# Carry rows by a one-hot product, and batch norm with the second gate as one stage, in a graph network block

## The diff under test

The right layer product, x times W_r with its bias, is computed in the maximum stage, over XT in place, and the weights are loaded and turned there. In the same stage a one-hot matrix of carry runs is built for every tile, ahead of the loop. In the combining stage the carry rows are no longer stored and gathered: TensorE forms those of a whole group in PSUM from the one-hot matrix and the carry rows, split into a high and a low fp32r part. Only the left product is left there, in halves of a group (448 columns), added on VectorE, and the batch norm statistics are taken there as the groups come out. Batch norm's scaling, turning back and adding, and the normalization and gate, are one stage that goes group by group.

```diff
+        bn6 = sb("bn6", [P, KF, NSC, 6])
...
+        hot = sb("carry_onehot", [P, NT, P], F32R, c=comb)
+        NHG, HB = NP // GW, 4
         with ExitStack() as c:
...
             ix = sb("max_gather_index", [P, NB, T], I32, c=c)
...
+
+            @block.tensor
+            def _(pe):
+                pe.wait_ge(s_mrf, 1)
+                for n, w in enumerate(quads):
+                    if n >= 2:
+                        pe.wait_ge(s_hot, n - 1)
+                    for t in range(w.start, w.stop):
+                        m = nc.tensor.matmul(cb[n % 2][:, t - w.start, :], mrf[:, t:t + 1].broadcast_to([P, P]), ident[:, :],
+                                             start=True, stop=True)
+                    m.then_inc(s_mrb, 1)
...
+                for n in range(NHG):
+                    if n >= 2:
+                        pe.wait_ge(s_rx, n - 1)
+                    for o in range(KF):
+                        for k in range(KF):
+                            m = nc.tensor.matmul(rb[n % 2][:, o, 0:GW], wt[:, 1, k, o * P:(o + 1) * P],
+                                                 XT[:, k, n * GW:(n + 1) * GW], start=(k == 0), stop=(k == KF - 1))
+                    m.then_inc(s_rp, 1)
...
+                for n in range(NHG):
+                    act.wait_ge(s_rp, n + 1)
+                    for o in range(KF):
+                        m = nc.scalar.activation(XT[:, o, n * GW:(n + 1) * GW], rb[n % 2][:, o, 0:GW], ACT.Identity,
+                                                 bias=bl[:, o:o + 1])
+                    m.then_inc(s_rx, 1)
...
+                for s, w_ in enumerate((a["L1_gnn_W_l"], a["L1_gnn_W_r"])):
+                    sp.dma_start(wn[:, s], w_.rearrange("(o p) i -> p o i", p=P)).then_inc(s_wl, 16)
+                with nc.allow_non_contiguous_dma(reason="256 values"):
+                    sp.dma_start(bl[:, :], a["L1_gnn_b_l"].rearrange("(k p) -> p k", p=P)).then_inc(s_wl, 16)
...
+                nc.vector.tensor_copy(mrf[:, :], max_run[:, :]).then_inc(s_mrf, 1)
+                for n, w in enumerate(quads):
+                    dve.wait_ge(s_mrb, n + 1)
+                    nc.vector.tensor_scalar(hot[:, w, :], cb[n % 2][:, 0:w.stop - w.start, :], node[:, 0:1], None,
+                                            ALU.is_equal).then_inc(s_hot, 1)
+                dve.wait_ge(s_hot, len(quads))
...
+        NM = 3
...
+            crow = sb("mcrow_parts", [P, 2, F], F32R, c=c)
+            ox, ge = sb("ox", [P, 2, TU, F], c=c), sb("mge", [P, NM, TU, F], c=c)
+            agt = sb("agt", [P, 2, KF, TU * P], c=c)
+            tb = [ps(f"agg_turned{b}", [P, 512], c) for b in range(2)]
+            ob = ps("layer", [P, KF, 512], c)
+            cp = ps("carry", [P, TU, F], c)
...
+            @block.gpsimd
+            def _(pool):
+                for t in range(NT):
+                    g, j = t // TU, t % TU
+                    if g >= NM and j == 0:
+                        pool.wait_ge(s_at, (g - NM + 1) * TU)
+                        alone(pool)
+                    pool.indirect_dma_start(ge[:, g % NM, j, :], None, max_tab,
+                                            bass.IndirectOffsetOnAxis(max_end[:, t:t + 1], 0)).then_inc(s_sg[g % NM], 16)
...
+                def carry(g):
+                    if g:
+                        pe.wait_ge(s_ag, g)
+                    for j in range(TU):
+                        for n in range(2):
+                            m = nc.tensor.matmul(cp[:, j, :], hot[:, g * TU + j, :], crow[:, n, :], start=(n == 0 and j % 2 == 0),
+                                                 stop=(n == 1 and (j % 2 == 1 or j == TU - 1)))
+                    m.then_inc(s_cp, 1)
+                def turn(t):
+                    pe.wait_ge(s_ag, t // TU + 1)
+                    if t >= 2:
+                        pe.wait_ge(s_as, t - 1)
+                    for k in range(KF):
+                        m = nc.tensor.transpose(tb[t % 2][:, k * P:(k + 1) * P], ge[:, t // TU % NM, t % TU, k * P:(k + 1) * P],
+                                                ident[:, :])
+                    m.then_inc(s_at, 1)
+                def products(g):
+                    pe.wait_ge(s_as, (g + 1) * TU)
+                    for n in range(2):
+                        if g or n:
+                            pe.wait_ge(s_la, 2 * g + n)
+                        for o in range(KF):
+                            for k in range(KF):
+                                m = nc.tensor.matmul(ob[:, o, 0:GW], wt[:, 0, k, o * P:(o + 1) * P],
+                                                     agt[:, g % 2, k, n * GW:(n + 1) * GW], start=(k == 0), stop=(k == KF - 1))
+                        m.then_inc(s_lp, 1)
+                carry(0)
+                for g in range(NG):
+                    for t in range(g * TU, (g + 1) * TU):
+                        turn(t)
+                    if g + 1 < NG:
+                        carry(g + 1)
+                    products(g)
+
+            @block.scalar
+            def _(act):
+                def relu(g):
+                    for n in range(2):
+                        cols = slice((2 * g + n) * GW, (2 * g + n + 1) * GW)
+                        act.wait_ge(s_la, 2 * g + n + 1)
+                        nc.scalar.activation(XT[:, :, cols], XT[:, :, cols], ACT.Relu).then_inc(s_lo, 1)
+                for t in range(NT):
+                    g, j = t // TU, t % TU
+                    act.wait_ge(s_at, t + 1)
+                    if g >= 2 and j == 0:
+                        act.wait_ge(s_lp, 2 * (g - 1))
+                    nc.scalar.activation(agt[:, g % 2, :, j * P:(j + 1) * P], tb[t % 2][:, 0:F].rearrange("p (k n) -> p k n", k=KF),
+                                         ACT.Copy).then_inc(s_as, 1)
+                    if j == TU - 1:
+                        relu(g)
...
-                nc.vector.tensor_copy(crow[:, :], bk[:, 0:F]).then_inc(s_mc, 1)
+                nc.vector.tensor_copy(crow[:, 0, :], tb[1][:, 0:F]).then_inc(s_mc, 1)
+                dve.wait_ge(s_mc, 5)
+                nc.vector.tensor_tensor(crow[:, 1, :], tb[1][:, 0:F], crow[:, 0, :].bitcast(F32), ALU.subtract).then_inc(s_mc, 1)
+                def add(g):
+                    for n in range(2):
+                        cols = slice((2 * g + n) * GW, (2 * g + n + 1) * GW)
+                        dve.wait_ge(s_lp, 2 * g + n + 1)
+                        nc.vector.tensor_tensor(XT[:, :, cols], XT[:, :, cols], ob[:, :, 0:GW], ALU.add).then_inc(s_la, 1)
+                chunks = lambda g: (g + 1) * TU * P // SC
+                def stats(g):
+                    dve.wait_ge(s_lo, 2 * g + 2)
+                    for n in range(chunks(g - 1), min(chunks(g), NSC)):
+                        for k in range(KF):
+                            v(nc.vector.bn_stats(bn6[:, k, n, :], XT[:, k, n * SC:(n + 1) * SC]))
+                for g in range(NG):
+                    b = g % NM
+                    dve.wait_ge(s_ow[g % 2], 16 * (g // 2 + 1))
+                    dve.wait_ge(s_sg[b], 16 * TU * (g // NM + 1))
+                    nc.vector.tensor_tensor(ge[:, b], ge[:, b], ox[:, g % 2], ALU.max).then_inc(s_om, 1)
+                    dve.wait_ge(s_om, g + 1)
+                    dve.wait_ge(s_cp, g + 1)
+                    nc.vector.tensor_tensor(ge[:, b], ge[:, b], cp[:, :, :], ALU.max).then_inc(s_ag, 1)
+                    if g:
+                        add(g - 1)
+                        stats(g - 1)
+                add(NG - 1)
+                stats(NG - 1)
                 v.wait()
                 total["v"] = v.n
...
-            @block.sync
-            def _(sp):
-                sp.wait_ge(s_mc, 5)
-                store(sp, max_carry[0:P, :], crow[:, :])
-                sp.wait_ge(stored, total["stored"])
...
-                        for buf, ix, tab in ((ge, ie, max_tab), (gc, ic, max_carry)):
-                            pool.indirect_dma_start(buf[:, b, j, :], None, tab,
-                                                    bass.IndirectOffsetOnAxis(ix[:, b, j:j + 1], 0)).then_inc(s_sg[b], 16)
...
-                    v(nc.vector.tensor_tensor(ge[:, b], ge[:, b], gc[:, b], ALU.max))
-                    v.wait()
-                    nc.vector.tensor_tensor(ge[:, b], ge[:, b], ox[:, b], ALU.max).then_inc(s_ag, 1)
...
-                                nc.tensor.matmul(ob[q][:, o * P:(o + 1) * P], wt[:, 0, k, o * P:(o + 1) * P], ags[:, q, k, :],
-                                                 start=(k == 0), stop=False)
-                            for k in range(KF):
-                                m = nc.tensor.matmul(ob[q][:, o * P:(o + 1) * P], wt[:, 1, k, o * P:(o + 1) * P],
-                                                     XT[:, k, bass.ds(t * P, P)], start=False, stop=(k == KF - 1))
-                        m.then_inc(s_lp, 1)
...
-        gated("gate1", 8, a["L1_ffn_Wr"], None, keep=(mean1, rstd1), more=zero_slots)
...
```

(165 more changed lines are left out.)

256 lines of the change are left out of this document (69 added, 187 removed).

## The program it belongs to

```python
def _layernorm(x, axis=-1, eps=1e-05):
    m = jnp.mean(x, axis=axis, keepdims=True)
    v = jnp.var(x, axis=axis, keepdims=True)
    return (x - m) / jnp.sqrt(v + eps)
...
        xp = jax.nn.relu(x @ W_proj.T + b_proj)
        agg = jax.ops.segment_max(xp[src], dst, num_segments=n)
        out = agg @ W_l.T + b_l + x @ W_r.T
        out = jax.nn.relu(out)
        mean = jnp.mean(out, axis=0)
        var = jnp.var(out, axis=0)
        out = (out - mean) * jax.lax.rsqrt(var + BN_EPS) * gamma + beta
...
        rw = jax.nn.softmax(x @ Wr, axis=-1)
        topw, topi = jax.lax.top_k(rw, K)
...
    x = x + _L1_gnn_ref(_layernorm(x, axis=-1), edge_index, L1_gnn_W_proj, L1_gnn_b_proj, L1_gnn_W_l, L1_gnn_b_l, L1_gnn_W_r, L1_gnn_gamma, L1_gnn_beta)
    x = x + _L1_ffn_ref(_layernorm(x, axis=-1)[None], L1_ffn_Wr, ...)[0]
```

## Where the time went without the edit

| what | value |
|---|---|
| median of 3 runs | 4588.51 us (4587.76 to 4595.93) |
| time of the profiled execution | 4589.98 us |
| its span | 4588.3 us |
| PE / DVE / ACT / POOL busy, share of the span | 66% / 62% / 31% / 51% |
| L1588, running maxima: first and last start | 2179.9 and 3164.4 us |
| L2044, first instruction behind the gate stage | 3509.7 us |

### Profiler output for the unedited kernel

The page is one execution under the profiler, slowest core; times in us unless marked ns, Lnnn a source line. Parts: engine busy times, 40 slices in busy tenths (PEclk is TensorE's granted clock), DMA queues, the critical chain, the costliest instruction groups (busy, mean ns, idle before and its releaser), DMA issues. The chain is left out here.

```text
span 4588.3 us, 68770 instructions
## 1 busy us (share of the span) xinstructions
PE 3017.3 (66%) x14965; PEld 2166.8 (47%) x14966; DVE 2837.4 (62%) x5013; ACT 1412.0 (31%) x3833; POOL 2331.9 (51%) x2672
## 2 busy tenths in 40 slices
PE   4789999999974579985000000000749889999988
PEld 2345555555542265553000000000737579999966
DVE  5889999999974742326444444443143338888843
ACT  1523333333320032222000000000343148888841
POOL 1377777777745500000777777775700643333354
PEclk8989999999986768988555555555866999999999
DMA  4767777777764400002666666665412248887753
GB/s 127 257 192 232 233 233 234 233 233 234 233 207 129 116 6 0 0 0 68 206 203 206 213 206 206 212 206 169 124 43 113 75 153 237 236 237 237 237 158 105
DMA packets 542423, 774.29 MB, mean 169 GB/s; under 512 B 66644, under 2 KB 439661, under 8 KB 542363
## 3 DMA queue, kind: packets, MB, share of 16 engines
q1 hardware_dynamic: 437003, 472.20, 31.8%
q0 software_dynamic: 105360, 301.40, 22.2%
HBM read 486.33 MB, written 287.05 MB: 169 GB/s over the span
## 5 line engine op out<-in xcount | busy, mean ns | idle before, releaser
L830 POOL DMA_INDIRECT xl<-xl_tab,gather_index x832 | 822.8, 989 | 263.2 <-issue 204.9
L1566 POOL DMA_INDIRECT mb<-xp_tab,max_gather_index x784 | 749.8, 956 | 240.5 <-issue 220.5
L1609 PE MATMUL ft<-ident,last_max 128*128 128x128 f32 x2 | 0.7, 431 | 1006.4 <-PEq L1535 1006.4
L800 PE MATMUL segment_sum<-xl,same 128*128 128x260 f32 x1664 | 469.0, 405 | 28.3 <-ACT state L868 10.8
L1609 PEld LDWEIGHTS ft<-ident,last_max 128*128 128x128 f32 x2 | 0.3, 206 | 1006.8 <-issue 1006.8
L768 PE MATMUL zp<-xl,ident 128*128 128x512 f32 x832 | 439.6, 610 | 18.4 <-DVE q L917 10.2
L2224 PE MATMUL eh<-xt,ew_split 128*128 128x256 f32 x2736 | 397.5, 281 | 8.0 <-DVE xt L2300 8.0
L2338 POOL CAST ew_split<-ew_raw 128x256 fp32r<-128x256 f32 x458 | 211.1, 461 | 373.4 <-DVE ew_split L2296 226.4
L2209 PE MATMUL ey<-ew_split,eh_split 128*128 128x256 f32 x2736 | 394.5, 280 | 0.2 <-DVE eh_split L2314 0.2
L771 PE MATMUL zp<-xr_hi,onehot 128*128 x832 | 385.0, 484 | 0.0
L1588 DVE SCALAR_TENSOR_TENSOR mb<-mb,keep 128x256 f32<-128x256 f32 x672 | 326.6, 486 | 90.2
(11 more groups left out here) (435 smaller groups left out, 6454.9 us busy)
## 6 DMA issues: line engine op xcount, KB each, us to landing
soft_tab<-state SPq DMA_DIRECT2D x208, 528.0 KB
max_tab<-mb SPq DMA_DIRECT2D x112, 896.0 KB
ew_raw<-in_L_ffn_W1p SPq DMA_DIRECT2D x228, 256.0 KB, 4.9
ew_raw<-in_L_ffn_W2p SPq DMA_DIRECT2D x114, 256.0 KB, 5.0
ew_raw<-in_L_ffn_W2p SPq DMA_DIRECT2D x57, 512.0 KB, 6.3
dlb<-dl_tab SPq DMA_DIRECT2D x104, 256.0 KB, 3.4
slot_x<-slot_zeros SPq DMA_DIRECT2D x19, 768.0 KB, 19.8
xs<-slot_x SPq DMA_DIRECT2D x57, 256.0 KB, 3.8
```

The costliest lines, as they stand in the source:

```text
L800: nc.tensor.matmul(ob[t % 2][:, 0:XW], same[:, t, :], xl[:, k, t, :], start=True, stop=True).then_inc(s_o, 1)
L830: pool.indirect_dma_start(xl[:, k, t, :], None, xl_tab, bass.IndirectOffsetOnAxis(ix[:, k, t:t + 1], 0)).then_inc(s_row[k][t // HS], 16)
L1566: pool.indirect_dma_start(mb[:, b, t, :], None, xp_tab, bass.IndirectOffsetOnAxis(ix[:, b, t:t + 1], 0)).then_inc(s_mrow[b], 16)
```

## On the chip

Run time went down by 2.4%.

The changed kernel takes 4479.00 us (median of 4 runs, 4476.53 to 4481.11) against 4588.62 us: a ratio of 0.9757, with a 95% interval of 0.9741 to 0.9774. It is 110 us faster, inside the predicted range, with a larger gain than the predicted 80 us.

| stretch | before, us | after, us | difference |
|---|---|---|---|
| start of the span to the end of the last maximum | 3164.9 | 3159.9 | -5.0 |
| meeting of the engines, then the combining block's first instruction | 4.5 | 4.5 | 0.0 |
| that instruction to the first group's maximum | 33.3 | 11.0 | -22.3 |
| six periods of a group | 131.0 | 84.1 | -46.9 |
| last group's maximum to the batch norm aggregate | 37.8 | 33.7 | -4.1 |

A forecast was written before the change was run, and what follows sets the result against it. The gain was placed in serial stages between last maximum and routing, where TensorE and GpSimd's gathers share the limit: 63 us combining stage + 20 joined stage - 3 late maxima = 80 us, giving 4508 us, between 4455 and 4550.

The forecast's parts named there:

- TensorE and the gathers shared the limit of the combining stage: Combining stage: of 40 us, TensorE was busy 30 and GpSimd 29, so both were taken to limit the 21.8 us group.
- A group was predicted to take 16 us: Combining stage: a group takes 16 us against 21.8, by TensorE's work plus about 3 us of handoffs; 41 us less.
- storing the carry rows and loading weights at the start of the stage: Start of the combining stage: storing, loading and turning weights fall away, a gain of about 6 us.
- The batch norm statistics, 16 us: Combining stage: the statistics, 16 us on their own before, go under the stage and so are saved.
- The joined stage was to gain 20 us: Joined batch norm and gate stage: TensorE's work comes to about 110 us with a start of 10, against 138; 20 us gained.
- The late start of the running maxima: Maximum stage: building one-hot matrices delays the first maxima some 20 us, nearly hidden by four gather buffers; 3 us lost.
- The strongest way to the other side: Both stages: handoffs keep TensorE's clock at 0.50, groups take 22 us or more, late start shows in full; 4605 us.

## Review

### Why the prediction was right, and which terms were mis-sized

The kernel became 110 us faster, from 4588.6 to 4479.0 us; the prediction was 4508 us, 4455 to 4550. The main cause is the combining stage, which became 73 us shorter by the traces: its first maximum comes 22 us sooner, and a steady group takes 15.3 us instead of 22.1 us, because both engines that could hold it, GpSimd with its gathers and TensorE, were relieved at once. The joined batch norm and gate stage gave 33 us. The mechanism was the one forecast. The total hides larger errors in its terms: against the forecast the six periods gave 6 us more, the stage's start 16 us more, its end 12 us less, the joined stage 13 us more and the stretch up to the last running maximum 5 us less instead of 3 us more.

1. *That TensorE and the gathers shared the limit of the combining stage* was right in this sense, and it is shown: either one alone holds the pace. With the carry rows gathered from memory again, from the second maximum on, a group took 19.8 us, all of it gathers; with the right layer product put back into the stage it took 20.4 us, with TensorE the limit; with both put back 20.3 us; with neither 15.3 us. So relieving one of the two would have won nothing in a steady group, and relieving both won 5 us a group. In time the kernel lost 42, 36 and 60 us: the two do not add up in the groups, but they do at the ends of the stage, where the gathers cost 14 us ahead of the first maximum and the product 9 to 11 us behind the last one. All of this is measured in the new form of the stage. In the old trace the gathers led: VectorE waited for them ahead of every group's maximum, and GpSimd waited for TensorE to free a buffer for 7.6 us in all. Between the 20.3 us with both put back and the old 22.1 us lie the wider left products, 448 columns instead of 128 (49.1 us for all of them instead of 67.0 us), a third gather buffer, freed when a group is turned and no longer when its products are done, and the order of the work; these were not tried apart.

2. *A group was predicted to take 16 us,* 13 us of work on TensorE and 3 us of handoffs. That was sized well: a steady group takes 15.3 us, with 13.1 us of work by the rows of its three kinds. The average of 14.0 us over six periods, 47 us less than before where 41 us were forecast, is not a faster group. The first of the six gaps is 9.8 us, because TensorE makes the next group's carry rows before its first layer product, and the product that this gap lacks is done at the end of the stage.

3. *About 6 us were put down for storing the carry rows and loading weights at the start of the stage.* This was the term with the largest error: the first maximum comes 22.3 us sooner, 11.0 us into the block instead of 33.3. What was left out is the fill of the pipeline, the time until its first group is through the first step. Before, the gathers did not start until the carry rows were stored and the weights loaded and turned, and then fourteen of them, 17.5 us at 1.25 us each, stood ahead of the first maximum; now seven start with the block. Putting the gathers of carry rows back alone cost 14.2 us at this place.

4. *The batch norm statistics, 16 us, were to go under the stage.* They did, but the gain at the stage's end is 4.1 us by the traces and not 16: from the last group's maximum to the aggregate it is 33.7 us against 37.8. Behind that maximum now come the layer products of the last two groups, and the last group's turning, add, ReLU and statistics, in pieces as wide as a group or half of one. This pipeline fills sooner and drains longer, the drain being what is left to do behind the last group's maximum. That the errors of points 3 and 4 partly cancelled, 16 us against 12, was luck.

5. *The joined stage was to gain 20 us, TensorE being the limit,* and gained 33. TensorE is the limit, busy 82 of 97 us, but the forecast took its work for about 110 us with a start of 10; the loop took 97 us, with 82 us of work, and the start 7. Where the 33 us come from is shown in part. Doing the stage in two passes, without gates beside the next group's adding, costs 9 us. The other 24 us came in the first of the two passes, 45.1 us instead of 75.1 us from the aggregate to the first normalized tile, while the second, the gates, took 6 us longer than before: in the kernel before, 50.5 us of adding, with ScalarE's narrow scalings busy for 39.1 of them and TensorE at clock 0.50, and then 19.3 us of row statistics with TensorE idle, stood one behind the other. Narrow scaling alone, put into the two-pass kernel, cost 3.4 us, and statistics apart alone 5.3 us. So neither is the cause by itself. What is left is argued from the old trace and not shown: the old loop handed every tile from ScalarE to TensorE to VectorE through two small buffers, where the new one scales a whole group in place ahead of TensorE, and the statistics then followed in a pass that VectorE, waiting for TensorE during 32 us of the adding, could have done inside it. Neither the two together nor the handing over tile by tile was run in the new stage, so the cause of some 15 of the 33 us (24 less the 3.4 and the 5.3) stays open.

6. *The late start of the running maxima was priced at 3 us.* It cost nothing that shows: the one-hot matrices took 13 us and not 20, the first maximum came 3.1 us later behind the stage's first gather (13.7 us against 10.6), and the stage from the first gather to the last maximum took 992.2 us against 995.6 us. With 784 gathers issued every 1.25 us the stage is theirs. The right product there, on a TensorE that was idle, is free: the two kernels without it took 994.0 and 994.3 us for this stage, the five with it 992.2 to 994.0 us.

7. *The strongest way to the other side,* clocks of 0.50 in both stages with periods of 22 us and a late start in full, did not come about. The combining stage kept a granted clock of 0.84, between its levels of 1.2 and 2.4 GHz (0.50 and 1.00) nearer to the upper; the joined stage did stay at 0.52, near the lower one, and was faster all the same.

### What to carry to other kernels

Where either of two engines can hold a stage, price their relief together: here halving the gathers and taking a product off TensorE together brought a steady group from 20.3 us to 15.3 us, while with only one of them it stayed at 19.8 or 20.4 us. Price a stage as fill, steady groups and drain: the steady group was foreseen within 1 us, while the fill was off by 16 and the drain by 12, in opposite directions. A period averaged over few groups can hide this; look at the single gaps before you read it as a price. Work can be moved free of charge into a stage that another engine limits, as the right product was put under 985 us of gathers.

### What the runs showed of the hardware

A gather issued by GpSimd took 1.98 us where it met VectorE's maximum of two tensors in SBUF, at 3176.26 us, and 0.95 us beside the maximum whose second input is in PSUM, at 3178.55 us. It is not one case: in the changed kernel all four gathers that started while a maximum of the first kind ran took 1.71 to 1.98 us, three that were under way when it started took 0.94 or 0.95 us, and so did all eight that ran beside the second kind. So the carry rows in PSUM also spare the gathers: with the carry rows gathered, and both maxima in SBUF, the 98 gathers took (59.1 + 49.3)/98 = 1.11 us on average, and in the changed kernel the 49 took 1.02 us. The Trainium skill, "SBUF — State Buffer", section "Who interferes with whom", has it that a VectorE instruction with two SBUF inputs contends with a GpSimd instruction that reads SBUF; the trace agrees.

TensorE's clock did not stay low because the work was transposes. With the row statistics put into a pass of their own behind all adding, the transposes of the adding pass (94 in this window) were all that TensorE did from 3296.5 to 3316.9 us, and the granted clock there was 0.95, near the level of 2.4 GHz, up from 0.50 just ahead of it (3291 to 3297 us). With the statistics between the adds, so that VectorE took the tiles more slowly, TensorE was busy 22.3 of 38.1 us with the same transposes and the clock was 0.59; in the adding of the kernel before it was busy 32.9 of 50.5 us at 0.50. What else decides between the two levels is not shown here. The Trainium skill, "TensorE: Matmul & The Clock Gate", section "Part 4: PE-mode transpose", says that the full clock does not engage for transpose mode. Whether these fp32 transposes, which the trace lists as matmuls against the identity, run in that mode no run here shows; for them the clock did rise, and the measurement decides.
